# Expert weights addressed through a TensorE register that is loaded from a table in SBUF

### Which function is being tuned?

```python
x = L0_attn_x                                   # (32, 256, 128)
x = _layernorm(x + attn(x))
# feed-forward, xt = x as (tokens, 128), E = 8 experts of width 256
probs = softmax(xt @ Wg); topv, topi = top_k(probs, 2)
topv = topv / sum(topv); cw = zeros((T, E)).at[arange(T)[:, None], topi].set(topv)
h = gelu(einsum('td,edf->tef', xt, Wu))
y = einsum('tef,efd->ted', h, Wd)
moe = einsum('ted,te->td', y, cw)
shared = gelu(xt @ W1) @ W2
x = _layernorm(x + shared + moe)
```

### What does the change do?

A table of the numbers 0 to 8 is written in SBUF at the start by GpSimd. At each up step TensorE's instruction stream reads the entry of its expert from the table into a register, and the three stationary operands of each product are addressed through that register in place of a constant. TensorE waits for the table ahead of its first matmul.

```diff
+        expert_table = sb("expert_table", [1, NX], I32)
...
             def up(n, e, bank):
...
+                place = pe.value_load(expert_table[0:1, e:e + 1], min_val=0, max_val=NX - 1)
                 for c in range(NF):
-                    mm = three(bank[:, c * T:(c + 1) * T], [w[:, e, c * P:(c + 1) * P] for w in wu], of_batch(x1T, n))
+                    mm = three(bank[:, c * T:(c + 1) * T], [w[:, bass.ds(place, 1), c * P:(c + 1) * P] for w in wu],
+                               of_batch(x1T, n))
                 mm.then_inc(pe_up, 1)
...
             pe.wait_ge(dve_consts, 1)
+            pe.wait_ge(pool_consts, 6)
             for _ in range(WARM_UPS):
...
             pool.memset(minus_half[:, :], -0.5).then_inc(pool_consts, 1)
-            pool.wait_ge(pool_consts, 5)
+            pool.iota(expert_table[:, :], pattern=[[1, NX]], base=0, channel_multiplier=0).then_inc(pool_consts, 1)
+            pool.wait_ge(pool_consts, 6)
```

### Where does the old version spend its time?

The page is one execution under the profiler, slowest core; times in us unless marked ns, Lnnn a source line. Parts: engine busy times, 40 slices in busy tenths (PEclk is TensorE's granted clock), DMA queues, the critical chain, the costliest instruction groups (busy, mean ns, idle before and its releaser), DMA issues.

```text
span 158.7 us, 3908 instructions; the slowest of 8 cores (153.0 to 158.7 us)
## 1 busy us (share of the span) xinstructions
PE 127.4 (80%) x1480; PEld 93.0 (59%) x1480; DVE 119.0 (75%) x315; ACT 90.0 (57%) x184; POOL 88.8 (56%) x122
## 2 busy tenths in 40 slices
PE   6859968068885999569999999999996999869910
PEld 4426754024352368253776686899975978769910
DVE  4565867099999199194796774899989989988882
ACT  3336241122875147711588899787894799825400
POOL 8144964004797097701278863288786718697901
PEclk9996899857999699955999999999999999999997
DMA  5842959603497015200000000000001000010101
GB/s 114 179 133 65 108 106 102 103 7 105 126 105 170 4 30 77 28 0 4 0 4 4 0 4 0 4 2 6 0 4 33 0 4 0 0 39 0 32 5 33
DMA packets 7566, 6.92 MB, mean 44 GB/s; under 512 B 668, under 2 KB 6652, under 8 KB 7548
## 3 DMA queue, kind: packets, MB, share of 16 engines
q1 hardware_dynamic: 7404, 6.61, 22.7%
q10 hardware_dynamic: 144, 0.07, 0.3%
HBM read 4.12 MB, written 0.52 MB: 29 GB/s over the span
## 4 chain that ended last, share of the span: by engine, by line
PE 30%; DVE 24%; DMA 14%; POOL 14%; issue 11%; SPq 2%; ACT 2%; POOLq 0%; DVEq 0%
PE banks L550 10%; DMA rope_rows<-roped_lo 9%; DVE tokens L1091 8%; PE avbank L659 6%; DMA xT_in<-x_turned 5%; POOL probs L873 4%; PE banks L640 4%; PE banks L616 3%; POOL wide_lo L408 3%; PE banks L613 3%; POOL hid_lo L442 2%; DVE tokens L1017 2%; DVE tokens L1112 2%; DVE stacks L941 2%; POOL roped_hi L429 2%
## 5 line engine op out<-in xcount | busy, mean ns | idle before, releaser
L442 POOL TENSOR_TENSOR hid_lo<-wide_in,hid_hi 128x512 f16<-128x512 f32 x29 | 33.3, 1173 | 13.4 <-ACT wide_in L834 13.4
L873 POOL TENSOR_SCALAR_AFFINE_SELECT probs<-probs 128x256 f32<-128x256 f32 (+1 forms) x48 | 25.2, 541 | 18.8 <-ACT probs L802 17.9
L949 DVE TENSOR_REDUCE neg_max<-banks 128x2 f32<-128x512 f32 (+1 forms) x48 | 30.4, 683 | 6.2 <-PE banks L616 6.1
L802 ACT ACTIVATE probs<-banks 128x512 f32<-128x512 f32 x48 | 25.8, 608 | 11.0 <-PE banks L640 10.9
L833 ACT ACTIVATE hid_hi<-banks 128x512 f16<-128x512 f32 x36 | 22.9, 637 | 9.2 <-PE banks L550 9.2
L613 PE MATMUL banks<-causal,ident_bf 128*128 128x256 bf16 (+1 forms) x48 | 16.8, 351 | 13.0 <-DVE neg_max L949 8.0
L550 PE MATMUL banks<-wide_hi,hid_hi 128*128 128x128 f16 x144 | 25.3, 220 | 2.4 <-DVE tokens L1091 2.4
L550 PE MATMUL banks<-wide_hi,hid_lo 128*128 128x128 f16 x144 | 25.2, 219 | 0.0
L550 PE MATMUL banks<-wide_lo,hid_hi 128*128 128x128 f16 x144 | 25.2, 219 | 0.0
L834 ACT ACTIVATE wide_in<-banks 128x512 f32<-128x512 f32 x36 | 23.3, 646 | 0.0
L1091 DVE SCALAR_TENSOR_TENSOR tokens<-banks,gates,tokens 128x128 f32<-128x128 f32 x64 | 19.4, 344 | 2.6 <-DVE tokens L1091 0.5
(11 more groups left out here) (134 smaller groups left out, 266.8 us busy)
## 6 DMA issues: line engine op xcount, KB each, us to landing
wide_in<-w_up SPq DMA_DIRECT2D x3, 384.0 KB, 8.4
wide_in<-w_down SPq DMA_DIRECT2D x3, 384.0 KB, 4.7
stacks<-qk SPq DMA_DIRECT2D x8, 128.0 KB
stacks<-qk SPq DMA_DIRECT2D x8, 64.0 KB
tokens<-x SPq DMA_DIRECT2D x1, 512.0 KB, 9.3
out<-tokens SPq DMA_DIRECT2D x4, 128.0 KB, 2.0
xT_in<-x_turned SPq DMA_DIRECT2D x1, 384.0 KB, 7.9
rope<-rope_tables SPq DMA_DIRECT2D x1, 256.0 KB, 5.8
```

What stands on the lines that cost most here:

```text
L442: engine.tensor_tensor(hid[LO][:, e, :], hid_full[:, e, :], hid[HI][:, e, :], ALU.subtract).then_inc(semaphores["split_hidden"], 1)
L802: act.activation(probs[:, g, :], bank_of["score_group", n, g], ACT.Exp, scale=SCORE_SCALE).then_inc(act_exp, 1)
L873: pool.affine_select(out=block_of, in_=block_of, compare_op=ALU.is_ge, fill=0.0, base=0, pattern=[[0, heads], [1, P]], channel_multiplier= ...
L949: dve.tensor_reduce(maxima(n)[:, t, piece, HI, first:first + nh], bank_of["max_group", n, g].rearrange("p (h k) -> p h k", h=nh), AX_X, AL ...
```

### What were the times without the change?

| | us |
|---|---|
| device time, median of 2 runs | 158.96 (158.39 to 159.54) |
| span of the profiled execution, slowest core | 158.7 |
| spans of the eight cores | 153.0 to 158.7 |
| PE busy (share of the span) | 127.4 (80%) |
| DVE busy | 119.0 (75%) |
| ACT busy | 90.0 (57%) |
| POOL busy | 88.8 (56%) |

### What was expected?

TensorE, full or nearly so in the expert stage, was taken as the bound: 36 reads at 0.9 us make 32 us, less about 10 us hidden leaves 22; 159 + 22 + 0.5 gives about 182 us, range 164 to 203 us.

### Faster or slower?

New time over old: 1.031, so slower.

| | before | after |
|---|---|---|
| device time, median of 2 runs each, us | 158.96 | 163.78 (162.98 to 164.59) |
| ratio after / before | | 1.031 (95% interval 1.023 to 1.039) |
| span of the profiled execution, slowest core, us | 158.7 | 162.7 |
| spans of the eight cores, us | 153.0 to 158.7 | 159.8 to 162.7 |
| expert stage (first to last up matmul), us | 57.0 on every core | 61.4 to 61.6 |

The kernel is 3.1% slower, not the 14% that was forecast. In some executions the cores of one die were held at a lower clock; the ratios leave these out, and with them three of the four times of the kernel that reads twice.

The account below looks back on a forecast made before the run.

Parts of the forecast that it names:

- the 14% that was forecast: Whole kernel: about 182 us predicted from 159 us, with chance 0.91 for slower by over 2%.
- That TensorE is nearly full in the expert stage: Expert stage: TensorE busy 10.00 of 10 us from 100 us on, 9.25 from 120 us; work ahead of up steps is paid.
- A cost of 0.9 us for each read: Each of 36 up steps: table read plus register work for addresses, estimated between nothing and 2.0 us.
- matmuls already handed over still run for only some 0.15 us per load: Up steps: some 0.15 us per load hidden by running matmuls, part of about 10 us that does not reach the end.
- The 32 us of the prediction: Expert stage: 36 reads at 0.9 us each, before about 10 us is taken off, leaving 22 us.
- The prediction's rival: Up steps: reads finish during the preceding 0.65 us step; only the start is paid, 159.5 us; within 2% had chance 0.08.
- 4 us of idle time would soak up part of it: Expert stage: TensorE's idle time, 0.75 us in 10, about 4 us over the stage, absorbs part of the reads' cost.
- A later start, put at 0.5 us for the first products: Kernel start: table wait moves opening matmuls from 1.26 to about 2.6 us, costing the first products some 0.5 us.

### Why was the prediction wrong?

The main cause of the measured outcome: TensorE's sequencer, which hands the matmuls to the array, needs 1.13 us for the seven added instructions of one up step (the six matmuls with the first weights of one expert), and hands nothing over while it reads and checks. The six matmuls of the up step in front last 0.65 us. Of 36 up steps the 17 that stand behind another up step were late, by 0.42 us in the mean (at most 0.59) and 7.2 us together, the less the more matmuls were waiting when the read began. About half of the 9.1 us that the up steps lost in all was taken back from waits that were there before, and the expert stage went from 57.0 to 61.4 us on every core. With the nine entries read once, and the weights still addressed through registers, it took 57.0 us; with the reads done twice, 83.7 us.

- That TensorE is nearly full in the expert stage, and that what holds it there is paid: right. It was the one engine to which the time was added, as idle time that no other engine ended.
- A cost of 0.9 us for each read, with its register work: near, and too low. The step asks 1.13 us of the sequencer: 0.37 for the read, 0.29 for the comparison and assertion that check its bounds, 0.47 for the four address operations. The read that was at the centre of the estimate is a third of it; alone with its check it hides under six matmuls.
- That matmuls already handed over still run for only some 0.15 us per load: this is the step that failed, a term for which no row was given. Behind an up step all but 0.42 us of the 1.13 us was covered, and behind a down step (twelve matmuls with an expert's second weights) nearly all of it: 13 up steps behind down steps were late by 0.10 us at the most. The cost was charged in nearly full size 36 times, and 17 pairs and five steps behind router and transpose steps paid a part of it. The 32 us of the prediction were 9.1 us, of which 4.7 us came back out of waits that were there before.
- The prediction's rival, that the sequencer runs so far ahead of the array that every read is hidden, was half the truth. It gave one answer for all steps, while the order of the steps decides: up, down, up gives the array 1.32 us of work for each read, up, up only 0.65 us. The list of the steps would have shown which are which. The Trainium skill, "Advanced Engine Details and Errata" (Sequencer Loop), has engine instructions pushed into a queue and control instructions executed by the sequencer, with other engine instructions queued meanwhile. The queue agrees with the up steps behind down steps, where the reads started with 11 to 17 matmuls yet to start. That others are queued meanwhile is not what was seen: with the read and its check kept and the weights at constant addresses, the first matmul behind a read never started less than 0.64 us after it. The Trainium skill, "TensorE: Matmul & The Clock Gate" (Architectural detail), gives TensorE's queue as 64 entries deep; the most seen ahead here, 17 matmuls with their weight loads, stays well under it.
- That 4 us of idle time would soak up part of it: right in kind. Waits on other engines shrank by 4.7 us, the 1.7 us for the third sequence's tokens (x1T) among them.
- A later start, put at 0.5 us for the first products, as TensorE waits for the table: they moved by 0.7 us. With the wait for the table alone the kernel took 160.76 us, 1.7% over its kernel before (0.9% to 2.5%), so more than the step. With that wait moved away and all the rest kept it took 164.68 us, 3.6% over (2.0% to 5.2%), so the start isn't what makes the change slow. What share of the 4.8 us it has is not settled: the first up matmul came at 84.3 us in the kernel before, at 86.9 us in a kernel with the same start, at 88.1 us in the change (medians over the cores of one execution each).

### What carries over to other kernels?

A value read into a TensorE register costs the sequencer, not the array: count its instructions (the read, the bounds check, the address arithmetic), and compare their sum with the array's work since the last such stop, step by step along the order of the program. Below that it is free, above it only the excess is paid, so two parts that are each nearly free can be costly together: the expert stage took 57.0 us bare, 58.3 with the read and its check, 58.8 with the read and the addressing, 61.4 with all three. Read such values once, early, into registers of their own, at a place where a few us of TensorE's idle time do no harm (nine checked reads in a row took the sequencer 6.1 to 7.3 us, and the stage was back at 57.0 us), or put long steps between the reads.

### What did the runs show of the hardware?

- A matmul whose weights are addressed through a register is as fast as another: with the values read beforehand the stage took the same 57.0 us.
- A read of one 4-byte value from SBUF into a TensorE register is recorded with 0.30 us (median of 36 on one core; at most 0.49 us in the changed kernel), and holds the sequencer for 0.37 us. With its check it is 0.65 us from the start of one read to the start of the next, where two stand in a row. The Trainium skill, "DMA: Bandwidth & Descriptors" (Latency and other measured facts), gives a floor of some 600 ns for a tensor_load; the read alone was shorter here, half of that, so the measurement decides.
- A check of bounds is not free: the comparison and assertion behind each read take 0.29 us of the sequencer, not much less than the read (0.37 us).
- TensorE's sequencer was ahead of the array by at most 17 matmuls (each with its weight load) whenever a read began, and by just 17 behind steps of different length. What sets this is not shown.
- An operation on a register took 0.11 to 0.13 us of the sequencer, from the start of one to the start of the next, with matmuls handed over in between; with constant addresses only 0.02 to 0.07 us passed from the first of an up step's six matmuls to the next read.
- A read that follows a wait in the program starts only when the wait is over. With the read and its check kept and constant addresses, the idle time in front of the one up step for which TensorE waits long on VectorE grew from 1.73 to 2.39 us, the whole of the checked read.
